# Convolution scores with the low part of phi padded from 64 to 128 rows

### Which function is being tuned?

```python
theta = jnp.einsum('oc,bcn->bno', theta_w, xf) + theta_b      # 64 channels out of 256
phi = jnp.einsum('oc,bcn->bon', phi_w, xf) + phi_b[:, None]
g = jnp.einsum('oc,bcn->bno', g_w, xf) + g_b
attn = jax.nn.softmax(jnp.einsum('bno,bom->bnm', theta, phi), axis=-1)
y = jnp.einsum('bnm,bmo->bno', attn, g)
z = jnp.einsum('co,bno->bcn', w_w, y) + w_b[None, :, None]
# batch norm of z, plus x; then attention and experts on the tokens
```

### What was edited?

`phi_low` gets 128 rows instead of 64. Rows 64 to 127 are set to zero once per buffer, ahead of the first image, and VectorE goes on writing rows 0 to 63 for each image. The second score matmul takes all 128 rows of the theta stack as weights, which are the same weights as those of the first, and all 128 rows of `phi_low` as the moving operand; the low rows of theta meet zeros.

```diff
-        ph_low = [m.sb(f"phi_low{i}", [CI, N], F32R) for i in range(XS)]
+        ph_low = [m.sb(f"phi_low{i}", [P, N], F32R) for i in range(XS)]
...
                     pe.matmul(conv_ps[:, t, :], th[slot][:, t * P:(t + 1) * P], ph[slot][:, :], start=True, stop=False)
-                    pe.matmul(conv_ps[:, t, :], th[slot][0:CI, t * P:(t + 1) * P], ph_low[slot][:, :],
+                    pe.matmul(conv_ps[:, t, :], th[slot][:, t * P:(t + 1) * P], ph_low[slot][:, :],
                               start=False, stop=True).then_inc(s.s_done, 1)
...
-                nc.vector.scalar_tensor_tensor(ph_low[slot][:, :], side_ps[0:CI, THETA_PHI_BANKS[1], :],
+                nc.vector.scalar_tensor_tensor(ph_low[slot][0:CI, :], side_ps[0:CI, THETA_PHI_BANKS[1], :],
...
+            for low in ph_low:
+                nc.vector.memset(low[CI:P, :].bitcast(F32), 0.0)
             theta_phi(0, 0)
             read_g(0, 0)
             steps(step)(dve)
```

### Where does the old version spend its time?

The page is one execution under the profiler, slowest core; times in us unless marked ns, Lnnn a source line. Parts: engine busy times, 40 slices in busy tenths (PEclk is TensorE's granted clock), DMA queues, the critical chain, the costliest instruction groups (busy, mean ns, idle before and its releaser), DMA issues. The chain is left out here.

```text
span 2075.2 us, 33837 instructions
## 1 busy us (share of the span) xinstructions
PE 1869.8 (90%) x12215; PEld 1299.7 (63%) x12215; DVE 1295.3 (62%) x4064; ACT 986.5 (48%) x1714; POOL 835.5 (40%) x1169
## 2 busy tenths in 40 slices
PE   6999999968999999999999933999999999999996
PEld 3667776652444444444444422888888898889985
DVE  3565666638878877888888656454555555555553
ACT  1455544433556555556556612454445544454430
POOL 2455555553333333333333302344445444444421
PEclk9999999977999999999999976999999999999997
DMA  2266666673454454445444213242333333332356
GB/s 67 92 214 216 215 212 209 203 263 104 113 146 133 122 136 122 133 113 144 133 124 132 74 41 112 33 90 42 84 67 71 65 62 69 67 89 42 46 159 213
DMA packets 181694, 247.40 MB, mean 119 GB/s; under 512 B 29197, under 2 KB 144406, under 8 KB 175383
## 3 DMA queue, kind: packets, MB, share of 16 engines
q1 hardware_dynamic: 155604, 210.74, 33.2%
q0 software_dynamic: 24576, 33.57, 9.9%
q10 hardware_dynamic: 1348, 0.93, 0.1%
HBM read 127.20 MB, written 117.44 MB: 118 GB/s over the span
## 5 line engine op out<-in xcount | busy, mean ns | idle before, releaser
L1076 DVE CUSTOM_DVE_ANT_0 sums_seen<-s_ps,future 128x512 bf16<-128x512 f32 (+3 forms) x1024 | 446.5, 485 | 113.6 <-PE s_ps L906 111.0
L1054 ACT ACTIVATE prob<-s_ps 128x512 f32<-128x512 f32 x640 | 363.0, 599 | 292.5 <-PE s_ps L922 287.8
L1218 POOL TENSOR_SCALAR_AFFINE_SELECT prob<-prob 128x256 f32<-128x256 f32 (+1 forms) x640 | 231.7, 363 | 452.8 <-ACT prob L1054 442.8
L1447 PE MATMUL out_ps<-w_part,h_part 128*128 128x256 f32 x3072 | 365.7, 280 | 10.9 <-DVE out_part L1592 10.9
L1431 PE MATMUL h_ps<-exT_part,w_part 128*128 128x512 f32 x1536 | 363.4, 396 | 7.0 <-DVE exT_part L1547 7.0
L1447 PEld LDWEIGHTS out_ps<-w_part,h_part 128*128 128x128 f32 x3072 | 358.1, 189 | 12.5 <-DVE out_part L1592 12.5
L1391 POOL DMA_INDIRECT acc<-out,rows x128 | 201.9, 1577 | 404.5 <-DVE out L1595 394.5
L1431 PEld LDWEIGHTS h_ps<-exT_part,w_part 128*128 128x128 f32 x1536 | 289.5, 190 | 69.8 <-DVE exT_part L1547 7.6
L1492 ACT ACTIVATE h_raw<-h_ps,b 128x512 f32<-128x512 f32 x256 | 176.3, 688 | 311.2 <-issue 202.2
L906 PE MATMUL s_ps<-k_stack,q_stack 96*128 96x512 bf16 (+3 forms) x1024 | 261.4, 318 | 61.4 <-DVE mx L1076 47.3
L1571 DVE TENSOR_TENSOR h_part<-h_raw,h_part 128x512 fp32r<-128x512 f32 x256 | 177.2, 692 | 197.7 <-ACT h_part L1492 197.7
(11 more groups left out here) (182 smaller groups left out, 2304.4 us busy)
## 6 DMA issues: line engine op xcount, KB each, us to landing
qk_dram<-qk_parts SPq DMA_DIRECT2D x64, 384.0 KB, 3.4
q_stack<-qk_dram SPq DMA_DIRECT2D x32, 768.0 KB, 6.3
k_stack<-qk_dram SPq DMA_DIRECT2D x32, 768.0 KB, 8.8
qk_dram<-qk_parts SPq DMA_DIRECT2D x64, 256.0 KB, 3.4
v_dram<-v_out SPq DMA_DIRECT2D x16, 1024.0 KB, 5.8
v<-v_dram SPq DMA_DIRECT2D x16, 1024.0 KB, 5.7
w_raw<-in_W SPq DMA_DIRECT2D x16, 1024.0 KB, 5.9
x_in<-in_x SPq DMA_DIRECT2D x16, 512.0 KB, 6.8
```

The source lines that it names most:

```text
L1054: nc.scalar.activation(prob[:, j % SLOTS, f, :], s2_ps[:, (j * FILLS + f) % 2, :], ACT.Exp, scale=DK ** -0.5).then_inc(s.e_done, 1)
L1076: last = nc.vector.tensor_tensor_reduce(spare[2 * x + n][:, 0:size], s1_ps[:, x, col:col + size], keep.future[:, N - size:N], 1.0, MASKED, ...
L1218: nc.gpsimd.affine_select(out=block, in_=block, compare_op=ALU.is_ge, fill=0.0, base=0, pattern=[[0, len(cols)], [1, P]][2 - len(block.sha ...
L1447: mm = pe.matmul(out_ps[:, i % 2, 0:C], h1[g % 2][a][:, f, i * P:(i + 1) * P], w2[c][:, f, :], start=(f == 0 and j == 0), stop=(f == FB - ...
```

### How fast was the old version?

| | before |
|---|---|
| time, median of three runs | 2073.59 us |
| the profiled execution's own time | 2076.89 us |
| its span in the profile | 2075.2 us |
| mean granted TensorE clock | 0.947 |
| TensorE (PE) busy in the span | 1869.8 us, 90% |
| weight loads (PEld) | 1299.7 us, 63% |
| VectorE (DVE), ScalarE (ACT), GpSimd (POOL) | 62%, 48%, 40% |
| from 200 to 300 us, in the convolution stage: PE, DVE, ACT busy | 97.72, 61.26, 51.62 us of 100 |
| granted clock in the same stretch | 1.00 |

### What happened to the run time?

About level: a run takes 0.42% less time than it did.

The changed kernel took 2065.77 us (median of seven runs, 2064.09 to 2066.38) against 2073.59 us (median of seven, 2071.01 to 2080.71). The ratio is 0.9958, with a 95% interval from 0.9944 to 0.9972: faster by 0.4%, or 7.8 us between the medians. It lies in the range that was given, 2.8 us above the forecast of 2063 us.

A forecast was written before the change was run, and what follows sets the result against it. TensorE was taken to set the convolution's pace at 25.1 us per steady image, with the exponentials limiting the gain. Fifteen images gaining 0.75 us each give 11 us, hence 2063 us, range 2054 to 2076.

The forecast's parts named there:

- That the change of row count was what kept the load from hiding: Convolution score matmuls: if changing row counts forbids overlap of weight loads, equal rows give 1.5 us of TensorE per image.
- the sign: Score matmuls' weight loads: each 0.18 us load starts only after 0.24 us of idleness, so it isn't hidden.
- That half of it would be lost again: Wait before the transposes: grows from 0.57 to about 1.3 us; the last exponential starts only 0.75 us earlier.
- The sum: Whole convolution stage: fifteen images gain, the last image gains nothing; together 11 us, 0.5%.
- The feared slower clock: Steady images: the longer wait lowers TensorE's clock in each, ending near 2100 us; chance of slower 0.09.
- The price assumed for one fall, 2.8 us: First image's clock fall: transposes took 2.88 instead of 1.97 us, matmuls behind lost about 1.9 us more.
- The zero fill: Zeroing the padding rows before the first image: falls into VectorE's wait for that image.

The follow-up runs named there:

- the short softmax: Kernel before and changed kernel, each with convolution row maxima and exponentials over 128 of 512 columns, other probabilities zeros written once: 2058.77 us and 2038.56 us.

### Why was the prediction right, and where its size was off?

**The main cause.** The kernel became 7.8 us faster because all eight score matmuls of an image now have the same row count, which lets the weight load of each start while the matmul ahead of it runs: the matmuls start 0.23 us apart instead of 0.43 us, 1.5 us less TensorE time per image. About half of that, 0.75 us, shortens the image, 10.5 us in the fourteen steady images; the rest is spent in a longer wait for ScalarE's exponentials.

**That the change of row count was what kept the load from hiding** was read from 0.24 us of idle time ahead of the weight loads, and assumed, not shown. It held. With the 64-row matmuls left unpadded, but ordered so that equal row counts stand next to each other, idle time stood only at the changes, two equal neighbours took 0.66 us instead of 0.86 us with different weights, and the kernel took 2065.53 us, 7.1 us less than the kernel before beside it. With four matmuls of 128 rows and then four of 64, the eight took 2.24 us instead of 3.40 us. But the sign was weaker than the conclusion: the projections of theta and phi show the same 0.24 us with 128 rows throughout and with loads that do start a matmul early. What told more was that the score matmuls came 0.43 us apart and other fp32r matmuls of 512 columns 0.24 us.

The Trainium skill, in "TensorE: Matmul & The Clock Gate", section "Step-by-step: what each phase is for", says that the engine pulls a weight load ahead of running matmuls when the row groups of the two don't conflict or the load goes to the background weight buffer. The traces show such pulling ahead between neighbours of equal rows, and no case of it where the count changes between 64 and 128: at all 352 such changes, in the four traces that have them, the load starts at most 4 ns ahead of its own matmul. The same section of the Trainium skill says that the time of a load doesn't depend on the number of rows. The traces agree: 183 ns with 64 rows and 188 ns with 128.

**That half of it would be lost again** was the step which kept the forecast near 11 us instead of 22 us. It said that the exponentials would fall back to ScalarE's own pace, 0.66 us apart, and that the first would start only 0.15 us earlier. Measured: 0.66 us apart, the first 0.18 us earlier, TensorE's wait for the last 1.34 us where 1.3 us was forecast, and 25.14 - 24.39 = 0.75 us per image, as forecast. With maxima and exponentials cut to a quarter of the columns, the same padding was worth 1.33 us per image and 20 us in all. And with the score matmuls shortened by 1.2 us but the first block finished later, an image took 25.27 us, no less than before.

**The sum was mis-sized, in two places.** First, the first image was counted at 0.75 us. In the traces it gained 3.4 us, since the clock fell in it before and stayed at 1.00 after. Attention then starts 13.9 us earlier, not 11. It isn't shown that the padding kept the clock up: with the matmuls only put in another order, the wait in the first image was 1.61 us, against 1.59 us in the kernel before, and the clock stayed at 1.00. How often it falls in the first image of the kernel before stays open, since only one profile of it was taken; that execution took 2076.89 us, 3.3 us more than the median.

Second, the sum took it that what the convolution gains arrives whole at the end. In this pair of traces attention, routing and experts, whose code is the same, took 1607.5 us after and 1604.4 us before. Four other profiles with the same code there (two of them on the other values of the short softmax) have 1595.7 to 1601.4 us, so these stages scatter by 12 us. Of the 13.9 us, 10.7 us are left between the two profiled executions and 7.8 us between the medians. That 7.8 us were measured and not 11 is within that scatter and within the interval (0.28% to 0.56%, 6 to 12 us); whether anything of the gain is really given back behind the convolution stays open. That the 10.7 us come so near to the forecast of 11 us is luck: the first image gained 2.6 us more than was counted, and the later stages took 3.1 us longer in this pair. The chances (0.47 faster, 0.44 the same) had been close to even.

**The feared slower clock** (a longer wait that lowers TensorE's clock in every steady image) was a real danger but did not come. In the steady images of the changed kernel the granted clock is 1.00 from 60 to 395 us, with a wait of 1.34 us in nearly all of them and 1.6 us at the longest. With the four 128-row matmuls put ahead of the four 64-row ones, the wait was 1.87 us (1.78 us in one image), the clock fell to 0.50 in seven of fourteen images, each such image took 1.5 us longer, and the kernel took 12 us more than before. The price assumed for one fall, 2.8 us, was nearly twice that.

**The zero fill** costs nothing: its 1.57 us lie in a wait of VectorE that is still 6.44 us long behind it.

### What carries over to other kernels?

Where matmuls of different row counts alternate, look whether each weight load starts together with the matmul ahead of its own, or only with its own; idle time ahead of the loads alone doesn't tell. Padding with zero rows took away all the changes of row count here, and an order that puts equal counts side by side took away half of them, at about 0.2 us for each. Before counting such a saving, find the first wait behind it and the chain that ends that wait: run that chain at its own pace, read from a place in the trace where nothing holds it up, and what is left of the saving is the difference. A saving on TensorE that only lengthens a wait can cost time, if the clock falls in it.

### What was not expected of the hardware?

The wait alone doesn't tell whether the clock falls. In one trace the same wait of 1.87 us (1.78 us in one image), behind the same matmuls, was followed by a clock of 0.50 in seven steady images and of 1.00 in seven others. In the first image a wait of 1.59 us was followed by 0.50 in the kernel before, and one of 2.21 us by 1.00 in the changed kernel, where the score matmuls ahead of it started 0.23 us apart instead of 0.43 us.

Nor does this spacing tell it. With the unpadded matmuls ordered so that equal rows are neighbours, the first image waited 1.61 us and kept 1.00, and its transposes took 1.97 us:

```profile
49.44 1.97 PE L467 MATMUL conv_ps<-ident,conv_prob 128*128 128x128 f32 x16 [1.61 <-ACT conv_prob L539]
```

With four of 128 rows and then four of 64, nearly as close together as in the changed kernel, it waited 2.90 us, the clock fell to 0.50, and they took 3.15 us:

```profile
50.17 3.15 PE L460 MATMUL conv_ps<-ident,conv_prob 128*128 128x128 f32 x16 [2.90 <-ACT conv_prob L532]
```

What decides it stays open.
